# An AdaLN block with linear attention and two mixtures of experts: the first three convolutions move to TensorE, a residual sum moves to ScalarE, a running state is summed in PSUM, and denominators are computed apart from numerators

**Profile.** The page is one execution under the profiler, slowest core; times in us unless marked ns, Lnnn a source line. Parts: engine busy times, 40 slices in busy tenths (PEclk is TensorE's granted clock), DMA queues, the critical chain, the costliest instruction groups (busy, mean ns, idle before and its releaser), DMA issues.

```text
span 359.8 us, 4977 instructions
## 1 busy us (share of the span) xinstructions
PE 277.6 (77%) x1633; PEld 216.5 (60%) x1633; DVE 235.8 (66%) x726; ACT 148.2 (41%) x278; POOL 120.7 (34%) x145
## 2 busy tenths in 40 slices
PE   2757638848599899989899989998430899999910
PEld 2333314425477687758678769887420689899900
DVE  3469999987859986689857555646653165645305
ACT  3750442336924467342644554545011073543200
POOL 3101171156100203401202146405476805655740
PEclk9986985995899999999999999999955799999975
DMA  7994003000030000000000001000111332221138
GB/s 229 408 383 194 1 1 118 0 0 0 1 118 0 2 0 3 2 0 2 0 2 1 2 7 54 0 4 30 32 45 45 90 92 59 75 74 32 51 104 283
DMA packets 14984, 22.86 MB, mean 64 GB/s; under 512 B 1904, under 2 KB 10224, under 8 KB 14320
## 3 DMA queue, kind: packets, MB, share of 16 engines
q1 hardware_dynamic: 12336, 17.26, 14.2%
q0 software_dynamic: 2048, 4.25, 3.6%
q10 hardware_dynamic: 576, 1.05, 0.8%
HBM read 13.02 MB, written 9.54 MB: 63 GB/s over the span
## 4 chain that ended last, share of the span: by engine, by line
PE 52%; DVE 26%; issue 7%; ACT 6%; DMA 4%; POOL 4%; SPq 1%; POOLq 0%; DVEq 0%; ACTq 0%
PE ps L1182 48%; DVE nd L844 3%; DVE qp L832 3%; DVE kv L823 2%; PE ps L1203 2%; POOL line L395 2%; DVE acc L921 1%; DVE st L709 1%; DMA wmod_sb<-in_wmod 1%; ACT hid L572 1%; DMA wide<-chosen 1%; DVE rden L852 1%; DMA phi<-line 1%; DVE phi L805 1%; PE ps L1445 1%
## 5 line engine op out<-in xcount | busy, mean ns | idle before, releaser
L1182 PE MATMUL ps<-w_sb,hid 128*128 128x128 f32 x512 | 59.9, 276 | 0.7 <-DVE acc L921 0.7
L1182 PEld LDWEIGHTS ps<-w_sb,hid 128*128 128x128 f32 x512 | 58.8, 192 | 1.8 <-DVE acc L921 0.9
L572 ACT ACTIVATE hid<-ps,s_sb 128x512 f32<-128x512 f32 x64 | 43.3, 685 | 28.0 <-PE ps L1182 27.4
L1182 PE MATMUL ps<-kv,c_sb 128*128 128x512 f32 (+1 forms) x96 | 42.8, 560 | 5.5 <-DVE qp L832 4.4
L395 POOL DMA_INDIRECT line<-h3r,dest_i x32 | 31.2, 975 | 25.7 <-DVE dest_i L1017 17.2
L1182 PE MATMUL ps<-h2h,w1h 128*128 128x512 f32 x80 | 37.0, 463 | 0.5 <-ACT hid L572 0.3
L1182 PE MATMUL ps<-h2l,w1h 128*128 128x512 f32 x80 | 32.5, 407 | 0.0
L1182 PE MATMUL ps<-h2h,w1l 128*128 128x512 f32 x80 | 32.4, 405 | 0.0
L1182 PEld LDWEIGHTS ps<-wd_sb,hid 128*128 128x128 f32 x256 | 29.7, 192 | 0.9 <-ACT hid L273 0.2
L1182 PE MATMUL ps<-wd_sb,hid 128*128 128x128 f32 x256 | 30.0, 275 | 0.0
L1182 PEld LDWEIGHTS ps<-kv,c_sb 128*128 128x128 f32 x96 | 18.5, 214 | 18.8 <-issue 17.1
(11 more groups left out here) (193 smaller groups left out, 531.9 us busy)
## 6 DMA issues: line engine op xcount, KB each, us to landing
line<-wuh SPq DMA_DIRECT2D x8, 262.0 KB, 13.4
phi<-line SPq DMA_DIRECT2D x8, 262.0 KB, 2.9
wd_sb<-in_w_down SPq DMA_DIRECT2D x1, 2048.0 KB, 12.3
chosen<-wuh SPq DMA_DIRECT2D x4, 512.0 KB, 11.5
wst<-in_w_up SPq DMA_DIRECT2D x2, 1024.0 KB, 5.6
x_sb<-in_x SPq DMA_DIRECT2D x4, 256.0 KB, 6.5
wst<-in_w SPq DMA_DIRECT2D x1, 1024.0 KB, 7.7
w_sb<-in_w SPq DMA_DIRECT2D x1, 1024.0 KB, 10.0
```

The costliest lines, as they stand in the source:

```text
L572: a_.activation(hid[:, e % 2, u % FC, :], ps[:, B_UP[u % 2], :], ACT.Silu, bias=s_sb[:, c:c + 1]).then_inc(hid_ready, 1)
L1182: return m.matmul(o, l, r, start=start, stop=stop)
```

**Starting point.**

| What | Value |
|---|---|
| Median of 3 runs | 362.34 us (361.98 to 363.7) |
| Profiled execution, its time | 361.64 us |
| Its span, first to last instruction | 359.8 us |
| PE busy (matmuls) | 277.6 us, 77% of the span |
| DVE busy | 235.8 us, 66% |
| ACT busy | 148.2 us, 41% |
| POOL busy | 120.7 us, 34% |
| Mean granted clock of TensorE | 0.900 of full speed |

**Task.**

```python
h = _layernorm(x, axis=-1) * (1 + ca) + sa
# inside the attention part, with x = h
xp = jnp.pad(x, ((0, 0), (2, 0), (0, 0)))
y = xp[:, 0:Tv] * w_dw[:, 0] + xp[:, 1:Tv + 1] * w_dw[:, 1] + xp[:, 2:Tv + 2] * w_dw[:, 2]
y = jnp.einsum('btd,ed->bte', y, w_pw)
x = x + y
qkv = jnp.einsum('btd,ed->bte', x, w_qkv).reshape(Bv, Tv, 3, H, Dh)
...
kv = k_phi[..., :, None] * v[..., None, :]
kv_prefix = jnp.cumsum(kv, axis=1)
k_prefix = jnp.cumsum(k_phi, axis=1)
num = jnp.einsum('bthd,bthdm->bthm', q_phi, kv_prefix)
denom = jnp.sum(q_phi * k_prefix, axis=-1, keepdims=True)
attn = num / (denom + 1e-06)
...
delta = x - jnp.concatenate([x[:, :1], x[:, :-1]], axis=1)
gate = jax.nn.sigmoid(jnp.einsum('btd,ed->bte', delta, w_gate) + b_gate)
x = x + gate * attn
```

**Modification.** Four edits are made.

1. For blocks 0 to 2 TensorE does the convolution itself: VectorE makes three 128x128 matrices `taps` once (each tap's weights times the projection, the third with the identity added, which is the residual), and `pointwise` is three products of the shifted `hT` with them. `conv0`, `conv_taps` and `residual1` are left for block 3 alone.
2. `x1T` of these blocks is written by ScalarE (`x1_evac`): one evacuation of 128x512, and one of a single column for blocks 0 and 2.
3. For tiles 1 to 6 TensorE adds the old state to the new products in PSUM by one more product with the identity, and VectorE writes `state` in one operation.
4. The denominators (16 columns) are made by one operation of VectorE from PSUM and the reduction, beside the numerators (128 columns) and not out of their sum.

Four small tiles are laid into `acc` to make room for `taps`, which changes no order.

```diff
-                act.wait_ge(hT_ready, blk + 1)
-                if blk >= 1:
-                    act.wait_ge(pw_ps, blk)
-                a_.activation(conv[:], cols(hT, blk, 0), ACT.Copy, scale=s_sb[:, S_DW:S_DW + 1]) \
-                    .then_inc(conv0_ready, 1)
+                if blk == LAST:
+                    act.wait_ge(hT_ready, blk + 1)
+                    a_.activation(conv[:], cols(hT, blk, 0), ACT.Copy, scale=s_sb[:, S_DW:S_DW + 1]) \
+                        .then_inc(conv0_ready, 1)
+
+            def x1_evac(blk):
+
+                act.wait_ge(pw_ps, blk + 1)
+                ins = a_.activation(cols(x1T, blk, 1), ps[:, pw_bank(blk), :], ACT.Copy)
+                if blk % BPB == 0:
+                    ins = a_.activation(x1T[:, blk // BPB, 0:1], ps[:, pw_bank(blk), 0:1], ACT.Copy)
+                ins.then_inc(x1_ready, 1)
...
             a_.preload_act_table(ACT.Exp)
+            x1_evac(0)
             modulation_rows()
...
                     query(s)
+                    if b + 1 < LAST:
+                        x1_evac(b + 1)
...
+            def tap_weights():
+
+                dve.wait_ge(proj_in, 16)
+                for k in range(2):
+                    v.tensor_scalar(taps[:, k, :], proj_sb[:, 0:P], s_sb[:, S_DW + k:S_DW + k + 1], None, ALU.mult)
+                v.scalar_tensor_tensor(taps[:, 2, :], proj_sb[:, 0:P], s_sb[:, S_DW + 2:S_DW + 3], ident,
+                                       ALU.mult, ALU.add).then_inc(taps_ready, 1)
...
-                        .then_inc(state_ready, 1) if first else state_add(t)
+                        .then_inc(state_ready, 1) if t <= TPB else state_add(t)
...
-                    r, ins = 0, v.tensor_copy(rden[:, 1, 0:1], nd[:, 0, 0:1])
+                    r, ins = 0, v.tensor_scalar(rden[:, 0, :], nd[:, 0, D:NH9], DEN_EPS, None, ALU.add)
                 else:
-                    r, ins = 1, v.tensor_tensor(nd[:, 1, :], ps[:, B_M, D:D + NH9], nd[:, 0, :], ALU.add)
+                    v.tensor_tensor(nd[:, 1, 0:D], ps[:, B_M, D:2 * D], nd[:, 0, 0:D], ALU.add)
+                    r, ins = 1, v.scalar_tensor_tensor(rden[:, 0, :], ps[:, B_M, 2 * D:D + NH9], DEN_EPS,
+                                                       nd[:, 0, D:NH9], ALU.add, ALU.add)
                 ins.then_inc(tail_read, 1)
                 dve.wait_ge(tail_read, t + 1)
-                a = step(v.tensor_scalar(rden[:, 0, :], nd[:, r, DH * HEADS:NH9], DEN_EPS, None, ALU.add))
-                after(a)
...
             modulation()
+            tap_weights()
             ln1(1)
-            conv_taps(0)
-            residual1(0)
             first_features()
...
-                if f == 0 and live(b + 1):
+                if f == 0 and b + 1 == LAST:
                     conv_taps(b + 1)
-                if f == 1 and live(b + 1):
+                if f == 1 and b + 1 == LAST:
                     residual1(b + 1)
...
+                if blk < LAST:
+                    pe.wait_ge(hT_ready, blk + 1)
+                    if blk == 0:
+                        pe.wait_ge(taps_ready, 1)
+                    claim(pw_bank(blk), x1_ready, blk + 1)
+                    for k in range(3):
+                        last = mm(ps[:, pw_bank(blk), :], taps[:, k, :], cols(hT, blk, k), start=(k == 0), stop=(k == 2))
+                    last.then_inc(pw_ps, 1)
+                    return
...
+                    if t < TPB - 1:
+                        mm(ps[:, B_M, 2 * D + 16:2 * D + 16 + NH9], ident, state[:], start=False)
                     mm(ps[:, B_M, D:D + NH9], qT[:, t % 2, :], state[:])
```

More of the change, by code:

```diff
@@ L107, in block_kernel @@
         conv = sb("conv", [P, W])
+        taps = sb("taps", [P, 3, P])
         diff = sb("diff", [P, W])
@@ L161, in block_kernel @@
         count = sb("count", [P, E2])
-        second = sb("second", [P, E2, BT])
-        trash = sb("trash", [P, E2, BT])
         addr = sb("addr", [P, 4, BT])
-        in_first = sb("in_first", [P, E2, BT])
-        row_w = sb("row_w", [P, E2, BT])
         back_i = sb("back_i", [P, E2, BT], U32)
         back = wide[:, 0:TILES * 2 * D].rearrange("p (k t d) -> p k t d", t=TILES, k=2)
+        second, trash, in_first, row_w = (
+            acc[:, 0, i * E2 * BT:(i + 1) * E2 * BT].rearrange("p (e t) -> p e t", e=E2) for i in range(4))
         def gate_rows(e):
@@ L189, in block_kernel @@
         rstd_ready = [sem(f"rstd{i}_ready") for i in range(3)]
-        xh_ready, hT_ps, hT_ready, conv0_ready, conv_ready, pw_ps, x1_ready, diff_ready = (
-            sem(n) for n in ("xh_ready", "hT_ps", "hT_ready", "conv0_ready", "conv_ready", "pw_ps", "x1_ready",
+        xh_ready, hT_ps, hT_ready, taps_ready, conv0_ready, conv_ready, pw_ps, x1_ready, diff_ready = (
+            sem(n) for n in ("xh_ready", "hT_ps", "hT_ready", "taps_ready", "conv0_ready", "conv_ready", "pw_ps", "x1_ready",
                              "diff_ready"))
@@ L744, in ln1 @@
                 stats(0, blk, tiles(x_sb, blk))
+            def tap_weights():
[4 more added lines that the diff above has]
+                                       ALU.mult, ALU.add).then_inc(taps_ready, 1)
             def conv_taps(blk):
-                dve.wait_ge(conv0_ready, blk + 1)
+                dve.wait_ge(conv0_ready, 1)
                 h = hT[:, blk // BPB, (blk % BPB) * W:(blk % BPB) * W + W + 2]
@@ L756, in residual1 @@
                 dve.wait_ge(pw_ps, blk + 1)
[L757 to L762, removed]
+                v.tensor_tensor(cols(x1T, blk, 1), ps[:, pw_bank(blk), :], cols(hT, blk, 2), ALU.add) \
+                    .then_inc(x1_ready, 1)
             def rotate(blk):
@@ L1021, in slot_kinds @@
                 slot = c_sb[:, None, C_SLOT:C_SLOT + BT].broadcast_to([P, E2, BT])
-                step(v.tensor_tensor(second[:], slot, count[:, :, None].broadcast_to([P, E2, BT]), ALU.is_ge))
+                step(v.tensor_tensor(second, slot, count[:, :, None].broadcast_to([P, E2, BT]), ALU.is_ge))
                 after()
-                step(v.scalar_tensor_tensor(trash[:], second[:], -float(TOKENS),
+                step(v.scalar_tensor_tensor(trash, second, -float(TOKENS),
                                             c_sb[:, C_TRASH:].rearrange("p (e t) -> p e t", e=E2), ALU.mult, ALU.add))
@@ L1206, in pointwise @@
             def pointwise(blk):
-                pe.wait_ge(conv_ready, blk + 1)
-                if blk == 0:
-                    pe.wait_ge(proj_in, 16)
+                if blk < LAST:
[7 more added lines that the diff above has]
+                    return
+                pe.wait_ge(conv_ready, 1)
                 claim(pw_bank(blk), x1_ready, blk + 1)
@@ L1236, in prefix @@
                 if t % TPB != TPB - 1:
-                    mm(ps[:, B_M, 2 * D + 16:2 * D + 16 + NH9], phi[:, blk % 2, j, D:2 * D], vx[:, blk % 2, j, :])
+                    sums = 0 < t < TPB
+                    mm(ps[:, B_M, 2 * D + 16:2 * D + 16 + NH9], phi[:, blk % 2, j, D:2 * D], vx[:, blk % 2, j, :],
+                       stop=not sums)
                 if t % TPB != 0:
```

**After the run.** The kernel now needs 1.5% less time.

The kernel with the change takes **356.91 us** (median of 4 runs, 355.02 to 358.42), the kernel before on the same chip 363.02 (4 runs, 361.98 to 364.17). The ratio is 0.985 with a 95% interval of 0.981 to 0.989: 1.5% faster. The profiled execution took 356.21 us with a span of 354.4. The forecast of 359.3 had the sign; the time lies 0.1 us inside the lower end of its range (356.8).

A forecast was written before the change was run, and what follows sets the result against it. VectorE bounds the kernel up to 84 us, TensorE after. Gains of 2.5 us at the first expert and 0.5 after, 3.0 together, take 361.64 to 358.6; with 0.7 for the median, 359.3 us, range 356.8 to 361.8.

The forecast's parts named there:

- The start: Up to the first qkv product: VectorE waits for the projection weights and ScalarE evacuates x1T, 1.7 us later.
- Steps 0 to 3: Up to tile 3's first product: VectorE's saved taps, residual and state work, less the late start, bring it 2.8 us earlier.
- Steps 4 and 5: Tile 3's first product to tile 5's: TensorE's chain through gate and block 2's products sets the pace, gain 3.3 us.
- more gain: Rival: TensorE's clock rises some 4 us sooner, the gate comes 2 us earlier, about 357 us; chance 0.16.
- Step 6: Block 0's second normalisation: GpSimd's inv_std waits behind split(5), so it and the first expert gain 2.5 us.
- After 84 us: From the experts on: 0.5 us saved with tile 6 included; last stage's length unchanged within 1 us.
- No measurable change: Rival: late start and queues, lower clock or GpSimd's blocking eat the gain, 360.8 to 361.8 us; chance 0.23 in two forms.
- Slower: Rival: TensorE stays at the lower clock from tile 4's sums through block 2's products, 364 us; chance 0.08.
- the change doesn't give VectorE back anything: Rival: TensorE sets every start in the first stage, 361.8 us; far end of no change, whose two forms have 0.23.
- the early rise: TensorE's clock rising some 4 us sooner ahead of the gate, which then comes 2 us earlier; range's lower end, 356.8.

The follow-up runs named there:

- e9: The changed kernel with block 0 convolved as before and only blocks 1 and 2 on TensorE: 355.96 us, 0.987 of the kernel before.
- e5: The changed kernel run and profiled once more, unaltered: 357.33 us, 0.985 of the kernel before.
- e4: The changed kernel with two extra 128x512 products on TensorE ahead of block 0's gate: 359.83 us, 0.995 of the kernel before.
- e6: The changed kernel with VectorE's taps behind ln1(1) and six idle TensorE products ahead of the modulation: 354.51 us, 0.981 of the kernel before.
- e8: The changed kernel with GpSimd's split(5) put behind block 0's inv_std: 354.46 us, 0.976 to 0.986 of the kernel before.
- e10: The changed kernel with the edits of e6 and e8 together: 355.68 us, 0.982 of the kernel before.
- e11: The changed kernel with the edits of e9 and e8 together: 354.36 us, 0.982 of the kernel before.
- e3: The changed kernel with VectorE's taps behind ln1(1) and TensorE's three convolution products ahead of the modulation rows: 358.7 us, 0.990 of the kernel before.

**Why the prediction was right, and where its size was wrong.**

**The start.** Forecast 1.7 later, measured 2.07. The order on ScalarE was as told. The projection landed 0.34 later in this execution (VectorE's taps began at 9.69, not 9.35), which is most of the difference; the three operations took 0.66 to `ln1(1)`'s start where I gave 0.6. e9 shows that it was a loss and no slack as far as tile 3; in the time the 2 us are not told apart.

**Steps 0 to 3.** Forecast 2.8 at tile 3, measured 2.98, and 2.69 in e5. The outer product stood right behind the features, at 28.15 (forecast 27.7). The wait for GpSimd moved as expected: L864 took 0.17 inside GpSimd's L373, and `att` behind it 0.65, where a free one takes 0.39 (46.74 in this trace): the wait is 0.26 here, not 0.8. By the rule of the Trainium skill, "SBUF — State Buffer", "Who interferes with whom", the one with a single SBUF input runs and the one with two waits for a GpSimd instruction that began ahead of it; the trace agrees. Block 1's features and the next outer product were caught too (2.07 for the latter where the free one takes 1.36). One term of the sum was right by luck: of the 2.46 us that I took as block 1's taps, 1.0 was a wait for GpSimd of the same kind (L752 at 27.30 took 1.75, its like at 59.84 took 0.75; GpSimd's L373 began at 27.23). It went with the taps because in the change VectorE's outer product began at 28.15, ahead of L373 at 28.55, and it is GpSimd that takes longer there, 2.08 us for 1.26.

**Steps 4 and 5.** This is the step that was mis-sized: "The gate ends 2.3 earlier, at 62.4." It ended 5.22 earlier, at 59.53, since I held the clock of this stretch at the level of the earlier trace rows. The rest of the step held: from the gate's end to tile 5's product I had 4.9, and every kernel with block 2 on TensorE shows 4.83 or 4.84. The idle time of VectorE ahead of it, forecast at 2.5, was 0.22, since VectorE was ready at 64.14 (forecast 64.8) and TensorE came 3 us sooner than forecast. In e5, where the clock fell in this stretch as in the kernel before, the gate ended at 62.33 (forecast 62.4), tile 5's product came at 67.16 (67.3), VectorE idled for 1.16 and lost 0.97 more to a long L890, and the execution took 357.94 where the sum said 358.6. So the forecast's sum is what this kernel does with the clock of before, and the rival *more gain*, at about 357, is what it does with the clock's rise ahead of the stretch. I gave that 0.16; three of the twelve profiles with TensorE's convolution (the change, e4 and e6) show the stretch wholly at the upper level, and the time is a mixture of both. That the median fell inside the range is in part luck: two of its four runs, 356.21 and 355.02, lie under 356.8, and the gain of 6.1 us is twice the 3.0 of the sum.

**Step 6.** As told in its order: `split(5)` ended at 70.27 and `inv_std` began at 70.36 with no idle ahead of it. It gained 5.94, not 2.5, as the step ahead of it did. e8, e10 and e11 show that `split(5)` was the wait, worth 0.8 us.

**After 84 us.** From the first expert product to the last scatter it took 196.66 us, before 196.12: the same within 1 us, as told.

**VectorE's busy time** fell by 12.6, not 8. I had left out the waits for GpSimd inside the taps' second operation, the state's second operation and the old denominators, which are counted as busy. The groups of the changed kernel (busy time, mean ns of one):

```profile
L837 DVE TENSOR_TENSOR kv<-phi,vx 128x1152 f32<-128x1152 f32 x16 | 22.4, 1399 | 0.3
L864 DVE SCALAR_TENSOR_TENSOR rden<-ps,nd 128x16 f32<-128x16 f32 x14 | 2.3, 165 | 0.0
L880 DVE TENSOR_TENSOR state<-gtmp,state 128x144 f32<-128x144 f32 x6 | 1.9, 308 | 0.2
```

Before, the denominators' operation had a mean of 293 ns, the state's 394 and the taps' second 1001. Of what they lost, the outer products took back some: 1399 where they had 1354.

**The rivals.** *No measurable change* fell with t3 (2.98, not 0.3), but its mechanism is real: in e10 the three products met the lower clock and tile 1 waited 1.43, for which I had 1.5. *Slower* fell with the 7.76, and with e5 too, where the gate ended at 62.33 and the three products behind it took 2.80. That TensorE sets tile 5's start held (e4), without the loss that *the change doesn't give VectorE back anything* made of it. Three figures of the prediction were worked out loosely: 27.7 and five products of 0.91 make 32.3, not about 33; 364 leaves out the 0.7 between the profiled execution and the median; and 359.3 less the early rise's 2 is 357.3, not 356.8. None changes the order of the cases.

**What to carry to other kernels.**

Work taken from a busy engine is worth what the next engine in the chain lets through: sum the gain up to the first place where the other engine ends last (here the gate and block 2's products on TensorE), and go on from there with that engine's times. The same move that pays in a stage where VectorE ends last costs where TensorE does: blocks 0 to 2 gave 0.6% by themselves, block 3 cost 1.5 us in its own step. Where a stretch in the sum ran at the lower clock, give it two prices and call the time a mixture, and take a second profile of one kernel before a difference of 2 us is explained.

**What the runs showed of the hardware that was not expected.**

The clock falls at other times in other executions of one program: 44.0 to 47.4 in one of the changed kernel, 52.7 to 59.5 in the next, and the same 17 products took 7.76 or 10.27 us to the gate. What decides the moment stays open; with 24 idle products in steps 3 and 4 one profile still shows a fall of 3.4 us.

TensorE's first long products run at half pace while the column of the granted clock reads 1.00: the modulation rows took 3.18 us for four half products from 10.67 in the change, and in e3 1.88 us from 16.30; the taps' products 4.92 for six in e3 and 2.74 in the change. Whichever comes first pays.
